# An eight-core sparse attention kernel: when the third tile's adjacency is loaded, masked, scanned and sorted

**Trace summary.** One profiled execution on the slowest core, in us unless ns is written; L12 is line 12 of the kernel. 1 busy time (PEld: TensorE's weight loads), 2 busy tenths in 40 slices (PEclk: granted clock), 3 DMA queues, 4 the chain that ended last, 5 costly groups with the idle time before them and its releaser, 6 DMA issues.

```text
span 372.8 us, 7148 instructions; the slowest of 8 cores (353.6 to 372.8 us)
## 1 busy us (share of the span) xinstructions
PE 228.7 (61%) x2345; PEld 181.3 (49%) x2345; DVE 152.5 (41%) x484; ACT 139.7 (37%) x266; POOL 82.3 (22%) x93
## 2 busy tenths in 40 slices
PE   0453773688801288500478689997889967786610
PEld 0442443466501188200278556985679844655500
DVE  0338535443066610256746275413454231165510
ACT  1162963288730223250264236323535163232110
POOL 2000010000046135442443510454310424102110
PEclk9999986769955569855557758886888889699675
DMA  7985699497437696789769512658892688601000
GB/s 185 329 298 205 147 287 261 145 287 271 129 86 183 161 310 158 224 272 289 217 173 262 165 44 53 187 140 257 268 279 76 195 262 292 213 2 58 31 28 6
DMA packets 25097, 69.29 MB, mean 186 GB/s; under 512 B 6368, under 2 KB 6368, under 8 KB 23520
## 3 DMA queue, kind: packets, MB, share of 16 engines
q1 hardware_dynamic: 16032, 36.99, 32.6%
q0 software_dynamic: 9024, 31.79, 29.1%
HBM read 59.07 MB, written 9.70 MB: 184 GB/s over the span
## 4 chain that ended last, share of the span: by engine, by line
PE 43%; DVE 24%; issue 11%; ACT 8%; another core or an unknown queue 5%; DMA 3%; DVEq 1%; ACTq 0%; SPq 0%; POOLq 0%
PE psum L480 11%; PE psum L338 8%; DVE nth L855 4%; DVE stx L945 4%; PE psum L377 4%; PE psum L493 4%; PE psum L532 3%; DMA acol_sb<-in_acol 3%; PE psum L522 3%; PE psum L370 2%; PE psum L542 2%; PE psum L362 1%; ACT kvr L1253 1%; ACT aggT L1237 1%
## 5 line engine op out<-in xcount | busy, mean ns | idle before, releaser
L338 PE MATMUL psum<-cst,kvr 128*128 128x128 f32 x256 | 48.4, 329 | 18.8 <-ACT aggT L1237 14.5
L1237 ACT ACTIVATE aggT<-psum 128x512 f32<-128x512 f32 (+2 forms) x68 | 38.8, 574 | 33.3 <-PE psum L480 30.0
L338 PEld LDWEIGHTS psum<-cst,kvr 128*128 128x128 f32 x256 | 35.4, 170 | 30.4 <-issue 29.9
L480 PE MATMUL psum<-a,xl 128*128 128x112 f32 (+1 forms) x288 | 44.9, 330 | 3.6 <-ACT aggT L1237 2.1
L480 PEld LDWEIGHTS psum<-a,xl 128*128 128x128 f32 x288 | 43.6, 243 | 4.8 <-issue 4.7
L788 POOL DMA_INDIRECT xl<-htab,idx x36 | 34.0, 943 | 52.3 <-PE psum L480 32.6
L800 POOL DMA_INDIRECT kvr<-in_kv,idx x32 | 30.5, 953 | 63.4 <-DMA kvr<-in_kv,idx 42.1
L1237 ACT ACTIVATE kT<-psum 128x512 f32<-128x512 f32 x36 | 21.0, 596 | 25.5 <-PE psum L338 22.7
L1253 ACT ACTIVATE kvr<-kvr,nbx,rstdx 128x512 f32<-128x512 f32 x32 | 25.8, 814 | 2.2 <-DVE nbx L955 2.2
L522 PE MATMUL psum<-kT,q_blk 128*32 128x128 f32 x288 | 16.9, 310 | 8.1 <-ACT kT L1237 5.7
L855 DVE FIND_INDEX8 nth<-ones,mask 128x8 uint32<-128x520 bf16 x32 | 21.5, 694 | 0.0
(11 more groups left out here) (169 smaller groups left out, 383.2 us busy)
## 6 DMA issues: line engine op xcount, KB each, us to landing
kvr<-in_x SPq DMA_DIRECT2D x8, 1024.0 KB, 11.2
htab<-kvr SPq DMA_DIRECT2D x8, 1024.0 KB, 7.1
adjb<-in_kv SPq DMA_DIRECT2D x8, 1024.0 KB
adjb<-in_adj SPq DMA_DIRECT2D x3, 2048.0 KB, 14.5
kvr<-in_adj SPq DMA_DIRECT2D x1, 2048.0 KB, 14.0
kvr<-in_wt SPq DMA_DIRECT2D x1, 1024.0 KB, 10.7
w_sb<-in_w SPq DMA_DIRECT2D x1, 1024.0 KB, 8.0
cst<-in_consts SPq DMA_DIRECT2D x1, 592.0 KB, 4.7
```

What stands on the lines that cost most here:

```text
L338: last = pe.transpose(bank[:, c * P:(c + 1) * P], of(c), ident)
L480: last = pe.matmul(agg[n % 2][:, c * P:c * P + w_], xl[:, g, c * P:(c + 1) * P], a0[:, g, :, 0:NB[g]], start=True, stop=True)
L1237: return act.activation(to, of, ACT.Copy)
```

**Starting point.**

| | us |
|---|---|
| device time, median of 3 runs | 379.4 (372.74 to 395.46) |
| the profiled execution's own time | 374.35 |
| its span, core 6, the slowest | 372.8 |
| spans of the eight cores | 353.6 to 372.8 |
| busy: PE, DVE, ACT, POOL | 228.7, 152.5, 139.7, 82.3 |
| median from issue to landing, adjacency of 2048 KB into `adjb` | 14.5 |
| same, a store of 1024 KB to `htab` | 7.1 |
| DMA share of core 6, 85 to 90, 95 to 100, 100 to 105 us | 0.64, 0.63, 0.15 |
| granted clock of PE, 145 to 150, 160 to 180, 185 to 195 us | 1.00, 0.50, 0.50 |

**Task.**

```python
h = relu(layernorm(x))
hp = einsum('nd,hdf->hnf', h, W)
e = leaky_relu(f_src[:, :, None] + f_dst[:, None, :], 0.2)   # f_* = hp . a_src, hp . a_dst
att = softmax(where(adj > 0, e, NEG_FILL)); x = x + elu(att @ hp)
h = relu(layernorm(x))
s = where(adj > 0, (h_q . x2_k) * 64**-0.5, NEG_FILL)
x = x + softmax(s) @ v
```

**Modification.** The load of the third tile's adjacency (`load_adj(2)`) is issued in the pass, after the stores of group 5, instead of after the weights. ScalarE makes its mask after that of tile 1, ahead of the first phase. In phase 0 VectorE scans and sorts that tile ahead of `keep_o0(0)` and `residual0(0)`, where it did so behind `row_offset(0)`; TensorE's `degrees` and `sort_rows` of it stand where they do in phase 1. `load_adj(3)` keeps its place, and its wait for the third mask.

```diff
 tensor:
-                    if sorts and p:
+                    if sorts:
                         degrees(sort)
...
-                    if sorts and p:
+                    if sorts:
                         sort_rows(sort)
                     transpose_o0(p)
-                    if sorts and not p:
-                        degrees(sort)
...
                     if sorts:
-                        if not p:
-                            sort_rows(sort)
                         offsets(sort)
 sync:
                     if q == 4:
                         load_adj(1)
+                    if q == 5:
+                        load_adj(2)
...
                 sp.dma_start(w_sb[:], w.rearrange("(c p) n -> p c n", p=P)).then_inc(w_in, 16)
-                load_adj(2)
                 load_adj(3)
 vector:
-                    keep_o0(p)
-                    residual0(p)
                     if sorts and not p:
-                        row_offset(p)
                         scan_mask(sort)
                         shortlist(sort)
                         describe(sort)
                         place(sort)
                         unpack(sort)
+                    keep_o0(p)
+                    residual0(p)
+                    if sorts and not p:
+                        row_offset(p)
                     if sorts:
                         assign(sort)
 scalar:
                 copy(sum_s, acc[:, 0:P]).then_inc(sum_kept, 1)
+                make_mask(2)
                 keep_lanes(1)
...
                     if p == 0:
                         row_rstd_of(p)
-                        make_mask(2)
```

**Estimate beforehand.** The prediction took phase 0 to be bound by one serial chain where the change acts. Its terms, 15.5 - 2 - 2 = 11.5 us off a kernel near 374, gave 362 us, range 353 to 375.

**Effect.** Run time went down by 2.1%.

With the change the kernel took 364.8 us (median of 10, 362.3 to 376.8), against 372.4 for the kernel before beside it (median of 10): a ratio of 0.9786, 95% interval 0.9747 to 0.9825. Repeated among the experiments it gave 0.9718 (0.9636 to 0.980). So it is faster by some 2 to 3%, or 8 to 10 us. The 379.4 us above were the median of only three executions of the kernel before.

A forecast was written before the change was run, and what follows sets the result against it.

The forecast's parts named there:

- The main step: Phase 0: scan and sort (12.8 us) and mask wait (3.4 us) leave the serial chain; phase 1 starts 15.5 us earlier.
- The charge for the pass: End of the pass: the 2 MB load ahead of the last two table stores delays the first gather, costing 2 us.
- The give-back in the gathers: Tile 2's gathers, behind layer 1's: a shorter span asks for the same bytes at a higher rate, costing 2 us.
- TensorE at 1.2 GHz: Start of phase 1: TensorE, rested, still runs at 1.2 GHz although the phase begins some 15.5 us earlier.

**Why the prediction was right, and where it was off.**

The change loads the third tile's adjacency during the pass, masks it right behind, and scans and sorts it on VectorE before the first tile's output instead of after it. The prediction was 362 us, 11.5 us less than a kernel before taken at near 374; measured were 364.8 against 372.4, a ratio of 0.9786, and 0.9718 in a repetition. So its figure for the kernel before was 1.6 us too high, and of the 11.5 us some 8 to 10 came. Below, tiles and phases count from 0, so that phase 1 aggregates the second tile and tile 2 is the third; cores 0 to 3 are die 0, cores 4 to 7 die 1.

**The main step was right and is the cause.** It said that VectorE idles 21 us during tile 0's aggregation and then scans and sorts for 12.8 us with TensorE waiting, so that moving this work into the idle time starts phase 1 some 15.5 us earlier. Phase 1 started 15.2 us earlier, 173.6 instead of 188.8 (medians of the cores). With the load and mask early but the scan in its old place the kernel took 1.0003 of the time before (0.9955 to 1.0051): moving the transfer alone brings nothing. With the load in its old place and the scan and the description of the rows moved ahead it took 0.9867 (0.9789 to 0.9945): the mask is then made in the middle of the aggregation, VectorE gets it 11.8 us into its idle time, and placing and unpacking stay behind the output. The two parts are worth about 8 to 10 us together, 5 and 0 apart.

**The charge for the pass was wrong.** The prediction took off 2 us because a 2 MB load ahead of the last table stores would make the first gather late. It came at 108.0 us against 107.6, and at 107.3 in the repetition. The pass had room for the transfer: core 6 moved 362 GB/s instead of 219 at 85 to 90 us, and the DMA share was down to 0.09 at 100 to 105. A cost of about 3 us came elsewhere, on die 1 alone: see below.

**The give-back in the gathers was named but too small.** It took off 2 us for bytes asked for at a higher rate. From phase 1 to phase 2 the lead shrank from 15.2 to 10.8 us, 4.4 us in the median of the cores. Not the rate but the order took them: tile 2's gathers stand behind 14 others on GpSimd, of which phase 1 needs 9, and its preparation on VectorE waited 8.82 us for them on core 1, where before it followed the work ahead of it at once. With five of the 14 moved behind, that wait vanished, the lead at phase 2 was 16.4 us, and die 0's cores fell by another 6.0 us (347.2 to 341.2), while the same edit in the kernel before changed nothing (0.9996, interval 0.994 to 1.0052). That the sum of 11.5 us fits what an average core gained, 11.2 us on die 0 and 11.7 on die 1, is partly luck: 2 and 2 us were taken off where the medians show none and 4.4.

**The difference between the dies was left out.** The metric is the slowest core, in all executions compared one of die 1. Over all of them it gained 9.1 us, but 11.5 ± 1.0 where both kernels ran in one batch, where the dies' means fell by 11.8 and 12.4. Whether it gains less than the average core is therefore open. What the traces show is that the dies gain in different places. Die 1's output of tile 0 came at 158.5 us (mean of its cores) instead of 155.0, so that it led by 12.9 us at phase 1, and die 0 by 16.6. This goes with the early load and mask, for it is there with the scan late too (157.7), and not with only the gathers reordered in the kernel before (155.6). In phase 1 it is die 0 that loses: there the preparation of tile 2 waits 8.2 to 8.8 us for its gathers, on die 1 at most 2.3 (in the repetition 6.9 to 9.6 and 2.0 to 5.0). That is why the reordered gathers gave die 0 6.0 us and die 1 only 0.7, and why they did not bring the time below that of the change (0.9742, interval 0.9659 to 0.9825).

Why the early load or mask delays die 1 is open. Part of the delay is TensorE standing still with no releaser that the profile names: on core 5, 64 matmuls took 6.5 us instead of 3.7 in tile 0's projection. Such gaps summed to 3.8 to 6.6 us per core on die 1 before and to 3.0 to 15.1 after, and to at most 1.4 on die 0. They are not shown to set the time: a core with 15.1 us of them ended 7 us before one with 12.9.

The prediction also kept TensorE at 1.2 GHz at the start of phase 1. That was so: the first 16 matmuls took 3.69 us on core 1 against 3.73 before, and the granted clock was 0.50 there at 173 to 176 us and, before, at 189 to 192. After them the clock rose a little earlier than before. On core 1 it was 0.50 until 198 us before the change, 0.58 at 198 to 201 and 1.00 at 201 to 204, with TensorE busy all the time from 195 on; with the change, in which everything there comes some 15 us earlier, it was 0.83, 0.73 and 0.70 in the three stretches from 176 to 185 us and 1.00 at 185 to 188. The 56 matmuls behind the first 16 took 8.23 us instead of 9.48, a gain that the prediction did not have. The Trainium skill, "TensorE: Matmul & The Clock Gate", section "What's actually happening", says that the throttled state is the default and that activity releases it; the rows agree with it, 0.50 after the end of phase 0, in which TensorE mostly idled, and 1.00 once it had been busy.

**What to carry to other kernels.**

When an engine idles and then does independent work with everyone waiting, move the work into the idle time, and move its input early enough that it is there when the idle time begins: either alone brought half or nothing here. Then look at what the next stage waits for: in an in-order gather queue, transfers not needed yet become the new wait. Judge the gain on the cores that set the time, not on the one whose trace is read most easily: here a reordering that took 6.0 us off the cores of die 0 left the slowest core, on die 1, where it was.

**What the runs showed of the hardware.**

The dies are not alike under the same program: the cores of die 1 took 366.8 us against 358.4 before the change and 355.1 against 347.2 after, and with the gathers reordered 354.4 against 341.2. The clock does not account for it: the mean granted clock of die 1 was 0.819 against 0.813 before the change and 0.830 against 0.821 after. TensorE's gaps without a named releaser are found mostly there; die 0 had at most 1.4 us of them per core in the traces of the kernel before and of the change, and at most 4.0 in any trace. A possible origin is the supply of instructions: the profile lists an instruction queue of 22 packets and 0.36 MB, about 16 KB each. The Trainium skill, "Runtime: NRT & Kernel Launch", section "Instruction fetch mechanics", says that an engine's instructions are refilled in blocks of 16 KiB and that crossing a block is mostly hidden. The size agrees with the queue's packets, and die 0, with 0.6 to 1.4 us of gaps, would agree with the second part; whether die 1's gaps are such refills no run here shows.

A 2 MB load, 14.4 us from issue to landing in the median, put into the end of the pass did not make the first gather behind the pass later by more than 0.4 us, although the DMA share was already 0.63 to 0.66 there.
